# Two PSUM tiles of sums in both cosine passes of a graph network, with the tiles cleared by ScalarE

### Which function is being tuned?

```python
def _agnn_layer(h, src, dst, beta, n_nodes):
    norm = jnp.sqrt(jnp.sum(h * h, axis=-1, keepdims=True))
    nh = h / jnp.maximum(norm, EPS)
    e = beta * jnp.sum(nh[src] * nh[dst], axis=-1)
    m = jax.ops.segment_max(e, dst, num_segments=n_nodes)
    ee = jnp.exp(e - m[dst])
    den = jax.ops.segment_sum(ee, dst, num_segments=n_nodes)
    p = ee / den[dst]
    return jax.nn.relu(jax.ops.segment_sum(h[src] * p[:, None], dst, num_segments=n_nodes))

x = x + _L0_gnn_ref(relu(norm(x)), edge_index, edge_weight)   # edge pass
x = x + _L1_gnn_ref(relu(norm(x)), src, dst, beta)            # two cosine passes
x = x + _L2_gnn_ref(relu(norm(x)), w_a, src, dst, type_16)    # plain pass
x = x + _L3_gnn_ref(relu(norm(x)), src, dst, type_32, ...)    # plain pass
```

### Which lines change?

Both cosine passes get two tiles, one in bank 7 and one in the upper columns of bank 6 (the exponentials move from there to bank 2), and VectorE adds three groups behind in both. The products of zeros are gone in all five passes: ScalarE writes zeros to the tile when VectorE has added what it held, and TensorE waits for that.

```diff
-        p_exp = ps[:, 6, P:P + 2 * ITEMS].rearrange("p (s j) -> p s j", s=2)
+        p_exp = ps[:, 2, P + 4 * ITEMS:P + 6 * ITEMS].rearrange("p (s j) -> p s j", s=2)
-        p_items = {1: [ps[:, 7, 0:ITEMS * ROW], ps[:, 3, 0:ITEMS * ROW]], 2: [ps[:, 7, 0:ITEMS * ROW]]}
+        p_items = [ps[:, 7, 0:ITEMS * ROW], ps[:, 6, 512 - ITEMS * ROW:512]]
...
+            act.sem_inc(items_cleared, CREDIT)
...
+                def clears(at):
+                    to = p_items[at.two] if ps_.softmax else p_pair[:, at.three, :]
+                    act.wait_ge(added, done(e + at.g - (2 if ps_.softmax else 3)))
+                    nc.scalar.copy(to.rearrange("p (j f) -> p j f", j=ITEMS),
+                                   zeros[:, 0:ROW].unsqueeze(1).to_broadcast([P, ITEMS, ROW])).then_inc(items_cleared, 1)
...
-                    steps += [(3, penalty), (0, scores_rounded), (3, narrow_hots), (-1, falls), (-1, factors), (-1, exponentials),
-                              (3, wide_hots), (-2 if p == 2 else -3, idle)]
+                    steps += [(3, penalty), (0, scores_rounded), (3, narrow_hots), (-1, falls), (-1, factors), (-1, exponentials), (-1, clears),
+                              (3, wide_hots), (-3, idle)]
+                else:
+                    if p == 3:
+                        act.wait_ge(part_kept, 1 + NB * PARTS[2])
+                    steps += [(0, clears)]
...
-                                           in1=p_items[p][at.slot % len(p_items[p])], op0=ALU.mult, op1=ALU.add).then_inc(added, 1)
+                                           in1=p_items[at.two], op0=ALU.mult, op1=ALU.add).then_inc(added, 1)
...
-                    late = -2 if p == 2 else -3
                     steps = [(0, multiply), (0, dot_products), (0, scores), (-1, group_maxima), (-1, new_maxima),
-                             (late, sums_added), (-1, tops), (-1, one_hots), (-1, rises), (-1, less_maxima), (-1, messages)]
+                             (-3, sums_added), (-1, tops), (-1, one_hots), (-1, rises), (-1, less_maxima), (-1, messages)]
...
-                def opened(to):
-
-                    mm(to, zeros_b[:, 0:P], zeros_b[:, 0:PAIR], start=True, stop=False)
-
                 def sums_per_item(at):
-                    to = p_items[p][at.slot % len(p_items[p])]
-                    pe.wait_ge(added, done(e + at.g - len(p_items[p])))
+                    to = p_items[at.two]
+                    pe.wait_ge(items_cleared, done(e + at.g))
                     read_places(pe, at, ITEMS // 2)
                     pe.wait_ge(mass_made, done(e + at.g))
-                    opened(to)
                     pe.wait_ge(msg_made, done(ps_.gather + at.g))
                     for j in range(ITEMS):
                         last = mm(to[:, bass.ds(offset_of(at, j), ROW)], hot_f[:, at.two, j, :], msg[:, at.two, j, :],
-                                  start=False, stop=j == ITEMS - 1)
+                                  start=False, stop=j == ITEMS - 1, skip_group_check=True)
...
-                    pe.wait_ge(added, done(e + at.g - 3))
-                    opened(p_pair[:, at.three, :])
+                    pe.wait_ge(items_cleared, done(e + at.g))
```

More of the change, by code:

```diff
@@ L357, in gnn_program @@
         msg_made, summed = sem("msg_made"), sem("summed")
-        added = sem("added")
+        added, items_cleared = sem("added"), sem("items_cleared")
         def done(n):
@@ L1560, in work @@
                 if ps_.softmax:
-                    run_pass(pe, [(-2 if p == 2 else -3, idle), (-2, sums_per_item), (-1, maxima_of_edges), (0, spread_scores),
+                    run_pass(pe, [(-3, idle), (-2, sums_per_item), (-1, maxima_of_edges), (0, spread_scores),
                                   (2, rows_of_destinations)], blocks=blocks)
```

### What did one profiled run look like?

How to read it: one execution, slowest core, us unless ns; L and a number is a source line. 1 busy time by engine, 2 the same in 40 slices (tenths; PEclk the granted TensorE clock), 3 DMA queues, 4 the chain that set the end, 5 groups by cost and what they waited for, 6 DMA issues and landing times.

```text
span 15244.9 us, 121564 instructions
## 1 busy us (share of the span) xinstructions
PE 7912.4 (52%) x36524; PEld 6260.9 (41%) x36524; DVE 5325.3 (35%) x12172; ACT 2462.9 (16%) x5914; POOL 9417.3 (62%) x9933
## 2 busy tenths in 40 slices
PE   4311111233333487878878888885554554333333
PEld 1100001233323466666667777774333333333333
DVE  3422223222222355555545555553222222111111
ACT  0000000000000144444434444442000000000000
POOL 4377664566666566656556666665666665666666
PEclk5555555555555555555555555555555555555555
DMA  1000001111111211122122222222212222111111
GB/s 31 3 5 5 5 5 24 36 23 24 23 23 23 28 41 44 45 44 45 41 44 54 50 54 53 54 54 32 44 44 44 44 45 49 24 24 24 24 24 24
DMA packets 430129, 505.88 MB, mean 33 GB/s; under 512 B 235856, under 2 KB 245584, under 8 KB 417584
## 3 DMA queue, kind: packets, MB, share of 16 engines
q0 software_dynamic: 317504, 279.59, 11.9%
q1 hardware_dynamic: 97730, 214.09, 4.1%
q10 hardware_dynamic: 14316, 4.81, 0.2%
HBM read 397.49 MB, written 94.54 MB: 32 GB/s over the span
## 4 chain that ended last, share of the span: by engine, by line
another core or an unknown queue 41%; PE 24%; DVE 17%; issue 14%; DVEq 1%; ACT 1%; POOL 1%; SPq 0%; DMA 0%; ACTq 0%; POOLq 0%
PE ps L1500 6%; PE ps L1465 5%; PE ps L1516 5%; DVE pay_d L1303 2%; DVE pd L1047 2%; PE ps L1490 2%; PE ps L1475 1%; PE ps L1472 1%; DVE Z L1092 1%; DVE ps L1114 1%; PE ps L1534 1%; DVE Z L1153 1%; DVE pay_d L1161 1%; DVE Z L1089 1%
## 5 line engine op out<-in xcount | busy, mean ns | idle before, releaser
L642 POOL DMA_INDIRECT Z<-table,pd x4986 | 4703.7, 943 | 3194.5 <-issue 1616.8
L1516 PE MATMUL ps<-Z 128*128 128x65 f32 x9972 | 2399.3, 412 | 2748.9 <-issue 1472.9
L1516 PEld LDWEIGHTS ps<-Z 128*128 128x128 f32 x9972 | 2242.9, 326 | 3012.9 <-issue 1697.5
L1092 DVE TENSOR_TENSOR Z<-ps,pd 128x768 f32<-128x768 f32 x831 | 794.1, 956 | 5026.5 <-remote 4472.6
L621 POOL DMA_INDIRECT bins_dst<-slot_d x1612 | 1574.1, 976 | 926.1 <-issue 498.6
L642 POOL DMA_INDIRECT Z<-table_a,pd x1662 | 1568.0, 943 | 867.4 <-issue 478.8
L642 POOL DMA_INDIRECT Z<-table_b,pd x1662 | 1568.1, 944 | 825.1 <-issue 483.1
L1465 PE MATMUL ps<-pay_d,Z 128*128 x6648 | 1545.2, 420 | 98.8 <-issue 73.5
L1500 PE MATMUL ps<-Z 128*128 128x65 f32 x6648 | 1564.0, 422 | 0.0
L1465 PEld LDWEIGHTS ps<-pay_d,Z 128*128 128x128 f32 x6648 | 1488.6, 332 | 131.2 <-issue 129.0
L1500 PEld LDWEIGHTS ps<-Z 128*128 128x128 f32 x6648 | 1459.5, 329 | 186.5 <-issue 185.4
(11 more groups left out here) (238 smaller groups left out, 8004.6 us busy)
## 6 DMA issues: line engine op xcount, KB each, us to landing
pay_d<-locals_ SPq DMA_DIRECT2D x92, 1152.0 KB
Z<-table,pd POOLq DMA_INDIRECT x4986
table_b<-pay_d SPq DMA_DIRECT2D x192, 256.0 KB
Z<-table_a,pd POOLq DMA_INDIRECT x1662
Z<-table_b,pd POOLq DMA_INDIRECT x1662
bins_dst<-slot_d POOLq DMA_INDIRECT x1612
table_a<-kept SPq DMA_DIRECT2D x94, 256.0 KB
slot_d<-pay_d SPq DMA_DIRECT2D x62, 91.0 KB
```

Of the source, the lines that this page charges most:

```text
L642: nc.gpsimd.indirect_dma_start(rows[:, slot, j, 0:width], None, ps_.table, bass.IndirectOffsetOnAxis(ap=pdi[:, g * ITEMS + j, ps_.column:p ...
L1092: v.tensor_tensor(hot_d[:, at.three, :, :], every, nodes, ALU.is_equal).then_inc(hot_f_made, 1)
L1516: last = mm(p_pair[:, at.three, bass.ds(offset_of(at, j), ROW)], hot_d[:, at.three, j, :], given, start=False, stop=j == ITEMS - 1)
```

### What were the times without the change?

| what | value |
|---|---|
| median of 3 runs | 15224.51 us (15222.12 to 15239.04) |
| profiled execution: its own time, span | 15246.76 us, 15244.9 us |
| busy share of the span: PE, PEld, DVE, ACT, POOL | 52%, 41%, 35%, 16%, 62% |
| granted clock of PE, mean | 0.502 of full speed |
| products of zeros (L1490), all five passes | 1385, 687.5 us busy, mean 496 ns |
| gathers (L642), cosine and edge passes | 4986, 4703.7 us busy, mean 943 ns |
| clears of 390 columns by ACT | none |

### What was predicted before the run?

TensorE's turn, not the gathers, was taken to pace both cosine passes. Savings of 180 us in the second and 30 us in the first, none elsewhere, took 15225 us to 15015 us, range 14800 to 15220 us.

### Faster or slower?

Change in run time: +0.92%.

The changed kernel took 15372.4 us, median of 9 runs (15350.33 to 15402.84), against 15235.64 us of the kernel before (10 runs): 1.0092 times as long, 95% interval 1.0077 to 1.0106. It is 0.9% slower, clear of the noise; 15015 us, a faster program, was forecast. The profiled execution took 15393.16 us, with a span of 15391.3 us.

A forecast was written before the change was run, and what follows sets the result against it.

The forecast's parts named there:

- TensorE's turn sets the pace, not the gathers, which fill 5.7 us: Both cosine passes: TensorE's turn takes 9.36 and 9.30 us per group, while six gathers of 943 ns fill 5.7 us.
- The wait of 1.10 us and the zeros of 0.43 us are taken from the second pass; half of the 424 us is kept: Second cosine pass: 277 x 1.53 = 424 us if all were gained; half less a little, 180 us, was counted.
- In the first pass only the zeros go, worth 30 us: First cosine pass: only the 0.43 us product goes, at most 119 us; stalls eat most of it, leaving 30 us.
- The edge and plain passes wait for gathers; zeros and clears cost nothing there: Edge pass and plain passes: they wait for gathers, so products of zeros and clears cost nothing.
- Stalls that no engine's work explains: First cosine pass: turns of about 7 us broken by stalls such as 4.53 us; the second should take over some.
- the strongest way to slower: Second pass takes over the first's whole 2.1 us excess per group: 9.7 us, program about 15,330 us; slower given 0.14.

### Why was the prediction wrong?

**The main cause.** The second cosine pass takes 9.92 us per group instead of 9.29 us, 131 us in all, because TensorE's semaphore increments, by which the other engines learn that its products are done, now come late. Before, 6% of them came over 1 us after the recorded end of their product (late, below); now 58% do, by up to 10.5 us (mean of all 3.0 us), while GpSimd's gathers run close behind one another. With half of the gathers left out of the first pass of the changed kernel no increment was late, and a group took 6.67 us instead of 9.43 us; with a pause put between the groups' gathers in its second pass 28% were late, by 0.65 us in the mean of all, and a group took 9.11 us instead of 9.92 us, which was now the pace of the gathers with their pauses. That the gathers delay the increments is shown by this. The traces of all eight kernels that were run agree with it: call gathers with less than 1 us between them a run; in the middle of the cosine passes all 1820 increments whose product ended over 7.2 us (the length of six gathers) into a run and before its end were late, and of 1953 whose product ended over 1.5 us after the latest gather only 16 were, the stretch with half of the gathers not counted.

**What the change has to do with it.** Six gathers take 7.5 us, 1.25 us from one start to the next. The turn of 9.11 us (median) before left them about 2.1 us of rest per turn (445.4 us in 209 waits from 8180 to 10180 us): GpSimd's runs in the second pass were six long. The change took 0.43 us of zeros and a wait of 1.10 us out of the turn; a third of the runs are now twelve long, and short turns and long ones mostly follow one another (medians of the shorter and the longer half 8.5 and 11.5 us). By the timelines the short turn brings the next gathers up close, and the late increments then stretch the following one. A variant of the kernel before whose first pass had one tile, additions two groups behind and TensorE's zeros, so neither the second tile nor the clears nor an addition three behind, had strictly alternating turns of 8.5 and 12.2 us there, and 10.55 us per group instead of 9.34. This step from a shorter turn to denser gathers is read from the traces; no run lengthened the turn alone.

**"TensorE's turn sets the pace, not the gathers, which fill 5.7 us."** This premise of the prediction was wrong. The gathers were counted by the 943 ns of each without the 0.30 us between them, so 5.7 us stood for 7.5 us, and the 7.8 us turn that would be left if all were gained (9.30 less 1.53 us) lay next to that. The gathers mattered by what they did to TensorE's increments, which the prediction left out.

**"The wait of 1.10 us and the zeros of 0.43 us are taken from the second pass; half of the 424 us is kept."** This is the term that failed. Both did leave: VectorE's wait for the sums, 498.8 us from 8180 to 10180 us, is gone from the list of waits. But in its place ScalarE and VectorE wait for late increments (614.3 us for ScalarE's copies, 370.4 and 210.6 us for two steps of VectorE in the same stretch; such waits overlap). The term came out as a loss of 131 us where a gain of 180 us was forecast.

**"In the first pass only the zeros go, worth 30 us."** It lost 21 us. 57% of its increments were late, 63% before; that they set the changed kernel's pace there is shown by the 6.67 us per group without them, and for the kernel before it is inferred from the like share.

**"The edge and plain passes wait for gathers; zeros and clears cost nothing there."** Right as to the cost: they differ by 12 us at most. Whether gathers are what they wait for was not examined. In the cosine passes ScalarE's clears cost no more than the zeros that they replace: with the zeros back on TensorE and no clears the kernel was at 1.0085 times the kernel before, 1.0092 with the clears.

**"Stalls that no engine's work explains" in the first pass.** These were seen, and the strongest way to slower was built on them: 9.7 us per group in the second pass and 15,330 us. Measured were 9.92 us and 15,372 us. That the second pass takes over the stalls of the first was thus in the prediction, priced nearly right and given a chance of 0.14; what the stalls are, increments held up beside dense gathers, was not. A pass that already had the new order and was no faster per group, with less work in it, was the better witness than the sum of removed durations.

### What carries over to other kernels?

When one part of a kernel already runs in the form that a change gives to another, take its pace as the forecast, and its unexplained stalls as the thing to explain first. A wait taken from one engine's turn also closes the gaps of a producer that runs beside it; work out how much rest the producer keeps before counting the wait as won. Compare semaphores' updates with recorded ends when a wait is called "remote": here the two lay up to 10.5 us apart, and the waits ended at the updates.

### What did the runs show of the hardware?

TensorE's increments can reach the others 5 to 10 us after the recorded ends of its products while indirect gathers run densely, and arrive in a bunch (in one turn of the changed kernel's second cosine pass four came within 1.0 us, the first 9.7 us after its product's recorded end). The Trainium skill, Perfetto Trace Analysis, "Tensor Engine Instruction", says that the profiler estimates the end of a product from its size and that the increment follows when PSUM has acknowledged the writes. The traces agree where gathers are few: in the first pass with half of them left out no increment was more than 0.02 us behind its product's recorded end, and the median lag in the second pass before was 0.01 us, so the estimate isn't what is off by 10 us. The Trainium skill, SBUF — State Buffer, "Who interferes with whom", states that a DMA never contends with a compute engine; halving the gathers took the late increments of TensorE from 57% to none, so in this kernel the two do affect each other, at least in when the increments become visible. The page speaks of SBUF's ports, and no run here shows that these are the path.

By which path the gathers hold the increments is open, and so is whether GpSimd's making of the gathers or their transfers do it: halving them halved both. Past the sixth gather of a longer run the increments were late without exception (1820 of 1820 over the eight traces), and a rest of about 2 us between sixes mostly prevented it. Runs of six with shorter or uneven rests had late increments as well: 45% in the second pass of the changed kernel with its additions two groups behind in both passes, where 99 of the 210 rests were under 1.5 us, so that most of the sixes stood in close pairs. So the rest ahead of a run counts, and its length alone doesn't decide.
